# A two-layer perceiver: context rows normed on ScalarE and scaled on GpSimd, self attention scores by halves of the array, waits and copies moved

**Profile.** One profiled execution on the slowest core, in us unless ns is written; L12 is line 12 of the kernel. 1 busy time (PEld: TensorE's weight loads), 2 busy tenths in 40 slices (PEclk: granted clock), 3 DMA queues, 4 the chain that ended last, 5 costly groups with the idle time before them and its releaser, 6 DMA issues.

```text
span 2227.5 us, 38102 instructions
## 1 busy us (share of the span) xinstructions
PE 2117.4 (95%) x15104; PEld 1783.8 (80%) x15104; DVE 1567.6 (70%) x3214; ACT 866.7 (39%) x1709; POOL 602.3 (27%) x508
## 2 busy tenths in 40 slices
PE   6999999999999999999987989999999999999899
PEld 5998888888888898888875767777777777777778
DVE  6876667666677676776857787777877787867442
ACT  2334344343343433434424343434343434343320
POOL 5332224322243132431223232222222222220000
PEclk8999999999999999999999999999999999999999
DMA  7100011010110101100323122222222222221243
GB/s 227 39 27 32 20 39 39 20 39 20 39 39 20 38 21 39 33 26 20 98 62 115 57 62 66 76 76 75 65 74 65 77 76 77 76 77 39 87 136 129
DMA packets 95792, 135.88 MB, mean 61 GB/s; under 512 B 7361, under 2 KB 81025, under 8 KB 95617
## 3 DMA queue, kind: packets, MB, share of 16 engines
q1 hardware_dynamic: 95040, 132.91, 19.2%
q10 hardware_dynamic: 576, 0.54, 0.1%
HBM read 132.26 MB, written 1.18 MB: 60 GB/s over the span
## 4 chain that ended last, share of the span: by engine, by line
PE 78%; DVE 12%; ACT 5%; issue 4%; DVEq 0%; ACTq 0%
PE bank L1812 15%; PE bank L1839 15%; PE bank L2140 7%; PE bank L1822 5%; PE bank L2083 5%; PE bank L2101 4%; PE bank L2167 3%; PE bank L1785 3%; PE bank L2119 2%; DVE kcs L1360 1%; PE bank L1858 1%; PE bank L1851 1%; PE bank L2210 1%; PE bank L2444 1%; PE bank L2462 1%
## 5 line engine op out<-in xcount | busy, mean ns | idle before, releaser
L589 ACT ACTIVATE probT_high<-bank 128x512 fp32r<-128x512 f32 x256 | 139.2, 596 | 452.4 <-PE bank L1822 452.4
L1839 PE MATMUL bank<-probT_high,ctx_high 128*128 128x256 f32 x1024 | 295.8, 289 | 1.9 <-DVE probT_low L982 1.9
L1839 PE MATMUL bank<-probT_high,ctx_low 128*128 128x256 f32 x1024 | 288.2, 281 | 0.0
L1839 PE MATMUL bank<-probT_low,ctx_high 128*128 128x256 f32 x1024 | 288.1, 281 | 0.0
L447 POOL TENSOR_TENSOR ctx_high<-ctx_raw,ones 128x512 fp32r<-128x512 f32 x64 | 72.7, 1136 | 705.6 <-DVE stats_c L900 705.6
L2140 PE MATMUL bank<-probT,ctx_buf 128*128 128x256 f32 x1024 | 235.4, 383 | 10.8 <-DVE sm L1467 6.3
L2140 PEld LDWEIGHTS bank<-probT,ctx_buf 128*128 128x128 f32 x1024 | 193.7, 192 | 43.9 <-DVE sm L1467 9.3
L1812 PE MATMUL bank<-ctxT_high,qp_high 128*128 128x512 f32 x512 | 213.4, 417 | 5.2 <-DVE qp_low L928 5.2
L962 DVE TENSOR_REDUCE mx<-bank 128x1 f32<-128x1024 f32 x128 | 156.3, 1221 | 76.3 <-PE bank L1812 75.9
L514 POOL TENSOR_TENSOR ctxT_low<-xn,ctxT_high 128x512 fp32r<-128x512 f32 x64 | 80.1, 1284 | 463.2 <-ACT ctxT_high L690 463.2
L1812 PE MATMUL bank<-ctxT_high,qp_low 128*128 128x512 f32 x512 | 201.9, 394 | 0.0
(11 more groups left out here) (335 smaller groups left out, 4522.5 us busy)
## 6 DMA issues: line engine op xcount, KB each, us to landing
ctxT_raw<-in_ctx_T SPq DMA_DIRECT2D x16, 1024.0 KB, 5.1
ctx_raw<-in_ctx SPq DMA_DIRECT2D x16, 1024.0 KB, 5.5
xn<-in_ctx_T SPq DMA_DIRECT2D x16, 1024.0 KB, 5.1
big<-stats_rows SPq DMA_DIRECT2D x64, 256.0 KB, 6.0
ctx_buf<-in_ctx SPq DMA_DIRECT2D x16, 1024.0 KB, 5.5
big<-in_L_attn_Wq SPq DMA_DIRECT2D x8, 1024.0 KB, 5.1
big<-in_L_ffn_W SPq DMA_DIRECT2D x8, 1024.0 KB, 7.6
big<-in_L_attn_Wpost SPq DMA_DIRECT2D x7, 1024.0 KB, 5.5
```

Source lines behind the costliest of these rows:

```text
L589: act.activation(k.probT1[0][:, hf * 4:(hf + 1) * 4, pr * P:(pr + 1) * P], TP[hf].rearrange("p (c q) -> p c q", c=4), ACT.Copy).then_inc(k ...
L1839: m = pe.matmul(U[:, kk * 2 * P:(kk + 1) * 2 * P], k.ctx_hl[b][a][:, c, kk * P:(kk + 1) * P], k.probT1[p][:, c, :], start=c == 0 and a + p ...
```

**Timings so far.**

| | before |
|---|---|
| time, median of 3 runs | 2225.53 us (2221.14 to 2226.8) |
| time of the profiled execution | 2228.78 us |
| its span | 2227.5 us |
| TensorE (PE) busy | 2117.4 us, 95% |
| its weight loads (PEld) | 1783.8 us, 80% |
| VectorE (DVE) busy | 1567.6 us, 70% |
| ScalarE (ACT) busy | 866.7 us, 39% |
| GpSimd (POOL) busy | 602.3 us, 27% |
| chain that ended last | PE 78%, DVE 12%, ACT 5%, issue 4% |
| PE busy from 0 to 60 us | 38.38 us, DMA share 0.67 |
| PE busy from 110 to 1050 us | 921.54 us |
| PE busy from 1500 to 1700 us | 193.15 us; DVE 156.37, ACT 85.77, POOL 55.79 |

**Reference program.**

```python
x = x + L0_xattn(layernorm(x), ctx)      # 16 heads of 64, with biases
x = x + L0_attn(layernorm(x))            # compressed q and kv, rotary part, 16 heads of 16, causal
x = x + L0_ffn(layernorm(x))             # sqrt(real^2 + imag^2)
x = x + L1_xattn(ctx, layernorm(x))      # 8 heads of 64
x = x + L1_attn(layernorm(x))            # softmax, gelu, Wpost, residual
x = x + L1_ffn(layernorm(x))             # top-1 of 8 experts, 1024 hidden

def L1_xattn(x, latents):                # x is the context here
    xn = layer_norm(x, gamma_x, beta_x)  # (x - mean) * rsqrt(var + eps) * gamma + beta
    ln = layer_norm(latents, gamma_l, beta_l)
    k, v = split([xn, ln] @ Wkv)         # keys of the context are rotated
    return softmax(q @ k.T / 8) @ v @ Wo # q = ln @ Wq
```

**Patch.** Five things change. The norm of the context's rows in layer 1 goes from VectorE (`tensor_scalar` with mean and rstd) to ScalarE (`Identity` with a scale and a bias, for which VectorE turns the means into -mean x rstd once), and the product with gamma from VectorE to GpSimd. In layer 0's self attention each sequence's scores go to its own half of the output's partitions, with 64 columns of `qz2` as weights in place of 128. At the start the query's bias product comes behind the first scores and uses another bank. ScalarE's `transposed5` comes ahead of the exponentials of its step. TensorE's waits ahead of some self attention parts come after `average4`. Semaphores are renamed to fit; of the renaming nothing is shown.

```diff
 
+    def rows_scaled4(b):
+
+        for half in range(2):
+            pool.wait_ge(k.a_rows, 8 * T + 2 * b + half + 1)
+            part = k.ctx_buf[b % 2][:, half * KC // 2:(half + 1) * KC // 2, :]
+            pool.tensor_tensor(part, part, k.gb4[:, 0:1, :].broadcast_to([P, KC // 2, D]), ALU.mult).then_inc(k.g4_rows, 1)
+
     columns_normed4(0)
...
     masked_keys(T - 1)
+    rows_scaled4(0)
     columns_low4(1)
     columns_normed4(2)
+    rows_scaled4(1)
     columns_low4(2)
     columns_normed4(3)
+    rows_scaled4(2)
     pool.wait_ge(k.v3_x, T)
...
             columns_normed4(b + 1)
+        rows_scaled4(b)
 
...
         act.activation(k.qp1[q % 2][0][:, :, :], QP.rearrange("p (k n) -> p k n", k=KD),
-                       ACT.Copy).then_inc(k.a1_qhigh, 1)
+                       ACT.Copy).then_inc(k.a_rows, 1)
 
...
 
+    def rows_normed(b, half):
+
+        act.wait_ge(k.d_ctx[b % 2], 16 * (B // 2 + b // 2 + 1))
+        act.wait_ge(k.v4_stats, 3)
+        for c in range(half * KC // 2, (half + 1) * KC // 2):
+            at, row = b * KC + c, k.ctx_buf[b % 2][:, c, :]
+            m = act.activation(row, row, ACT.Identity, bias=k.mean_c[:, at:at + 1], scale=k.rstd_c[:, at:at + 1])
+        m.then_inc(k.a_rows, 1)
+
     def turned_queries(t, ps):
...
                 keys5(t - 1)
+            if t and n == 7:
+                transposed5(t - 1)
             exponentials4(q)
...
                 exponentials5(t - 1)
-            if t and n == 7:
-                transposed5(t - 1)
 
...
                 latent_keys(t + 1, TP[1])
+            if q == 0:
+                rows_normed(0, 0)
+            if n % 4 == 1:
+                rows_normed(b, 1)
+            if n % 4 == 3 and b + 1 < B:
+                rows_normed(b + 1, 0)
             if q >= 2:
...
 
-    def query_dot_bias(t):
+    def query_dot_bias(t, bank_=QP):
         dve.wait_ge(k.p1_qbk, t + 1)
-        ps = QP[0:S, 0:2 * BT * M1].rearrange("p (b m h) -> p b m h", b=BT, h=2)
+        ps = bank_[0:S, 0:2 * BT * M1].rearrange("p (b m h) -> p b m h", b=BT, h=2)
         if t == 0:
-            dve.tensor_copy(k.bqk1[:, :, :], QP[:, 2 * P:2 * P + 2 * M1].rearrange("p (m h) -> p m h", h=2)
+            dve.tensor_copy(k.bqk1[:, :, :], bank_[:, 2 * P:2 * P + 2 * M1].rearrange("p (m h) -> p m h", h=2)
                             ).then_inc(own.sem, 1)
...
         dve.tensor_copy(k.statsT4, QP[:, 0:2 * P].rearrange("p (n c) -> p n c", n=2)).then_inc(k.v4_stats, 1)
+        dve.scalar_tensor_tensor(k.mean_c[:, :], k.mean_c[:, :], -1.0, k.rstd_c[:, :], ALU.mult, ALU.mult).then_inc(k.v4_stats, 1)
 
...
         m.then_inc(k.v4_const, 1)
-
-    def rows_normed4(b, half):
-        dve.wait_ge(k.d_ctx[b % 2], 16 * (B // 2 + b // 2 + 1))
-        for c in range(half * KC // 2, (half + 1) * KC // 2):
-            at, row = b * KC + c, k.ctx_buf[b % 2][:, c, :]
-            m = dve.tensor_scalar(row, row, k.mean_c[:, at:at + 1], k.rstd_c[:, at:at + 1], ALU.subtract, ALU.mult)
-        m.then_inc(own.sem, 1)
-        own.next()
-
-    def rows_scaled4(b):
-
-        dve.wait_ge(own.sem, own.n)
-        for half in range(2):
-            part = k.ctx_buf[b % 2][:, half * KC // 2:(half + 1) * KC // 2, :]
-            dve.tensor_tensor(part, part, k.gb4[:, 0:1, :].broadcast_to([P, KC // 2, D]),
-                              ALU.mult).then_inc(k.v4_rows, 1)
 
...
     dve.wait_ge(k.d_wq1, 5 * 16)
+    queries(0)
+    query_low(0)
     bias_weights()
-    queries(0)
-    query_dot_bias(0)
-    query_low(0)
+    query_dot_bias(0, U)
     for half in range(2):
...
                 latents4_first(t + 1)
-            if q == 0:
-                rows_normed4(0, 0)
-            if m_ == 0:
-                rows_normed4(b, 1)
-            if m_ == 1:
-                rows_scaled4(b)
-            if m_ == 3 and b + 1 < B:
-                rows_normed4(b + 1, 0)
             if t < T - 1 and n == 3:
...
 
-    def query_dot_bias(t):
+    def query_dot_bias(t, ps=QP):
         pe.wait_ge(k.v1_xT, t + 1)
...
             pe.wait_ge(k.v1_bias, 1)
-            pe.matmul(QP[:, 2 * P:2 * P + 2 * M1], k.ones[:, :], k.bqbk1[:, :, :], start=True, stop=True)
+            pe.matmul(ps[:, 2 * P:2 * P + 2 * M1], k.ones[:, :], k.bqbk1[:, :, :], start=True, stop=True)
         for b in range(BT):
             for kk in range(KD):
-                m = pe.matmul(QP[0:S, 2 * b * M1:2 * (b + 1) * M1], k.xT1[:, kk, b * S:(b + 1) * S], k.wqbk1[:, kk, :],
+                m = pe.matmul(ps[0:S, 2 * b * M1:2 * (b + 1) * M1], k.xT1[:, kk, b * S:(b + 1) * S], k.wqbk1[:, kk, :],
                               start=kk == 0, stop=kk == KD - 1)
...
             mask_scores(TP[c], k.mask[:, :], 8)
+
+        for c in range(2):
             for b in range(BT):
-                m = pe.matmul(TP[c], k.qz2[:, c, b * S:b * S + P], k.km2[t][:, c, b, :, :], start=False,
-                              stop=b == BT - 1)
+                m = pe.matmul(TP[c][b * S:(b + 1) * S, :], k.qz2[:, c, 2 * b * S:(2 * b + 1) * S], k.km2[t][:, c, b, :, :],
+                              start=False, stop=True)
         m.then_inc(k.p2_S, 1)
...
     queries(0)
-    query_dot_bias(0)
     pe.wait_ge(k.d_wk1, 16)
-    pe.wait_ge(k.v1_qbk, 1)
     project(0)
...
             scores(q, 1)
+            if q == 0:
+                query_dot_bias(0, U)
 
...
         if s % 2 == 0 and kk == 0:
-            pe.wait_ge(k.v4_rows, 2 * b + 2)
+            pe.wait_ge(k.g4_rows, 2 * b + 2)
         for c in range(KC + 1):
...
 
-            if t >= 2 and n == 0:
-                pe.wait_ge(k.a5_gelu, t - 1)
             if t == 0 and n == 1:
...
                 pe.wait_ge(k.v5_x, t - 1)
-            if t == 0 and n == 3:
-                pe.wait_ge(k.v2_sub, T)
             if t and n == 4:
                 pe.wait_ge(k.a5_qkv, 3 * t - 1)
-            if t == 0 and n == 5:
-                pe.wait_ge(k.v2_oT, T)
-            if t and n == 5:
-                pe.wait_ge(k.v5_sub, t)
             if t == 0 and n == 7:
...
 
+            if t >= 2 and n == 0:
+                pe.wait_ge(k.a5_gelu, t - 1)
+            if t == 0 and n == 3:
+                pe.wait_ge(k.v2_sub, T)
+            if t == 0 and n == 5:
+                pe.wait_ge(k.v2_oT, T)
+            if t and n == 5:
+                pe.wait_ge(k.v5_sub, t)
             if t == 0 and n == 0:
...
```

More of the change, by code:

```diff
@@ L82, in semaphores @@
                                                   "x", "stats"))
-    k.a1_qhigh, k.a1_exp, k.a1_PThigh = (signal("a1_" + n) for n in ("qhigh", "exp", "PThigh"))
+    k.a1_exp, k.a1_PThigh = (signal("a1_" + n) for n in ("exp", "PThigh"))
+    k.a_rows = signal("a_rows")
     k.g_cT, k.g1_rows, k.v1_bias = signal("g_cT"), signal("g1_rows"), signal("v1_bias")
@@ L95, in semaphores @@
         signal(n) for n in ("v3_angle", "a3_trig", "p3_mm", "a3_sq", "v3_sum", "a3_root", "v3_x"))
-    k.d_g4, k.g4_made, k.g5_zero, k.v4_var, k.a4_sd, k.v4_rows = (
-        signal(n) for n in ("d_g4", "g4_made", "g5_zero", "v4_var", "a4_sd", "v4_rows"))
+    k.d_g4, k.g4_made, k.g5_zero, k.v4_var, k.a4_sd, k.g4_rows = (
+        signal(n) for n in ("d_g4", "g4_made", "g5_zero", "v4_var", "a4_sd", "g4_rows"))
     k.v4_xs, k.v4_xT, k.v4_q, k.p4_kl, k.a4_qkl, k.v4_const = (
@@ L925, in query_low @@
     def query_low(q):
-        dve.wait_ge(k.a1_qhigh, q + 1)
+        dve.wait_ge(k.a_rows, q + 1)
         high, low = k.qp1[q % 2]
```

**Estimate beforehand.** The prediction took TensorE, busy 95% of the span, as the bound. Its terms summed as 2225.5 - 18 - 12 - 3 = 2192.5 us; it forecast 2193 us, 8 in 10 between 2174 and 2211.

**Outcome.** New time over old: 0.985, so faster.

The changed kernel takes 2191.49 us (median of 4 runs, 2189.92 to 2193.19) where the kernel before, run beside it, takes 2225.94 us: the ratio is 0.985, with a 95% interval of 0.9833 to 0.9867, or 34.4 us less. The profiled execution has a span of 2188.6 us, 38.9 us under the span of before. That is 4.5 us more than the medians differ by: the profiled execution of before, at 2228.78 us, is slower than its median, and that of the changed kernel, at 2189.92 us, is faster than its own.

A forecast was written before the change was run, and what follows sets the result against it.

The forecast's parts named there:

- The term for layer 0's scores: Layer 0's self attention: 64-column products in both array halves save 15 of 30.4 us; 12 counted, since masks and loads stay.
- the one for layer 1: Layer 1's cross attention: row work off VectorE and reordered copy and waits cut TensorE's idle time; 18 us counted.
- the one for the start: Start: the query's bias product leaves the way to the first scores; 3 us counted as gained.
- an idle time of 10.7 us: Layer 1, TensorE ahead of the next tile's queries: read as ScalarE's smT copy queued behind an exponential.
- three waits of 29.5 us: Layer 1, TensorE's idle time: 12.5 us for probT, 10.7 ahead of the next tile's queries, 6.3 for sm.
- The discount: Layer 1: some of the 29.5 us of waits will only move, so 18 us are counted.
- the strongest reason for a slower kernel: Layer 1: ScalarE's four row norms delay TensorE, 77 us less overlap, GpSimd slows VectorE; about 2245 us; slower: chance 0.06.
- a row of 64-column products: Line 2150, ground for layer 0's term: products last 228 ns each, 512 occupy 21.9 us, so they run beside each other.
- a wait of 4.4 us for qp_low: Start: TensorE's wait taken to lie on the way to the first scores, ground for the 3 us.

**Why the prediction was right, and where its terms were not.**

The prediction was 2193 us and the kernel took 2191.49. The term for layer 0's scores held, the one for layer 1 was too small, and the one for the start had the wrong sign.

**Main cause.** Two parts of about equal size make up most of the 34.4 us: the place of one copy in ScalarE's queue, which saves some 13 us (12.9 and 14.5 in two runs), and layer 0's self attention scores by halves of the array, which save some 11. Then come the rows off VectorE with 8 us and TensorE's moved waits with 4 to 5; the new start costs about 1. The order of the first two is inside the error.

The copy first. TensorE can't begin the next tile's queries before ScalarE has copied its half of the transposed self attention weights (smT) out of PSUM. Before, that copy of 0.6 us stood behind the step's exponentials, which themselves waited for VectorE. The copy moved ahead alone, with all else as before, took the kernel from 2227.37 to 2214.47 us, 12.9 us less; put back alone in the changed kernel, it cost 14.5 us. In the middle of layer 1, where the granted clock is 1.00, it is 2.00 us per tile the one way (114.33 to 112.33) and 1.60 the other (112.76 to 111.16). ScalarE and TensorE in the kernel before, in the timeline from 1380 to 1395 us (start, length, engine; idle time before in brackets):

```profile
1384.62 0.69 ACT L715 ACTIVATE prob<-bank,few 128x512 f32<-128x512 f32 x1 [4.36 <-DVE few L1378]
...
1386.79 0.60 ACT L778 ACTIVATE smT<-bank 128x512 f32<-128x512 f32 x1
```
```profile
1387.48 2.02 PE L2052 MATMUL bank<-xT,w_q 128*128 128x128 f32 x16 [1.78 <-issue]
```

and the same place in the changed kernel, from 1366 to 1380 us:

```profile
1369.10 0.60 ACT L800 ACTIVATE smT<-bank 128x512 f32<-128x512 f32 x1 [2.75 <-PE bank L2207]
1370.72 0.69 ACT L737 ACTIVATE prob<-bank,few 128x512 f32<-128x512 f32 x1 [1.02 <-DVE few L1391]
```
```profile
1371.64 1.95 PE L2059 MATMUL bank<-xT,w_q 128*128 128x128 f32 x16
```

Before, ScalarE idles 4.36 us for the exponential's bias while the copy waits behind it, and TensorE starts 0.09 us after the copy ends. After, the copy runs in the gap ahead of the exponential, and TensorE has no idle time there. The prediction read an idle time of 10.7 us, whose releaser the trace did not name, as this copy. That was right.

**Layer 1 in all.** The prediction counted 18 us: three waits of 29.5 us that TensorE showed, less 11.5 for waits that would only move. The discount was near the mark. A wait of 4.5 us ahead of the last tile's average, which it had left out, went with the same copy; 7.9 us of the wait for probT stayed, and 7.5 us of new waits came. So the waits named fell from 34.0 to 15.4 us, 18.6 less. The time fell by more. In the middle of layer 1 a tile takes 111.16 us in place of 114.33, 3.17 us less, which makes 22 us over seven tiles and some 24 with what the last tile gained (4.5 - 2.3 = 2.2 us). Over five of these tiles TensorE's idle time falls from 20.3 to 7.7 us, and its busy time from 551.4 to 548.1 us as well, for the same products. The step that was mis-sized is to price the change by TensorE's listed waits alone; why its busy time falls with them is not shown.

**The rows off VectorE.** They pay 8.2 us, the second part of the change in layer 1 and the smaller one, although 119.4 us of VectorE's work moved. With the norm and the product with gamma back on VectorE, the kernel took 0.9887 of the time before in place of 0.985, and 112.31 us per tile in place of 111.16. TensorE then waited 21.3 us for the probT copy in place of 7.9, and no longer 5.2 us for ScalarE's `u`: 13.4 - 5.2 = 8.2. The prediction named the way that the 5.2 us arise, four row norms ahead of ScalarE's other copies, as the strongest reason for a slower kernel, with a price of up to 77 us. The wait is there, but only once per tile. ScalarE still waits 71 us in all for TensorE's averages ahead of its copies to `u`, so there was room for 2.1 us of norms at a time; that this is why the rest did not come is argued, not tested.

**TensorE's moved waits.** They pay 0.62 us per tile with the copy ahead and 0.64 with it back, 4 to 5 us in all; put back alone, they took the kernel to 2197.1 us, 5.6 us over.

**Layer 0's scores by halves of the array.** Predicted 12 us of a busy time of 30.4. The line's busy time fell by 14.6 us, from 30.1 to 15.5; from the first of these products to the last of the seventh tile the trace takes 840.9 us in place of 851.0, which makes 11.5 us for eight tiles, and with full-width scores again the kernel took 0.99 of the time before, 11.1 us more. TensorE is busy 98% of that stage, and about four fifths of the halved occupancy go into the time. The size was right, and its ground was thin: the prediction took it from a row of 64-column products of 228 ns each, of which 512 occupy 21.9 us. That is an overlap by a factor of five, more than two halves side by side can give, and full-width products overlap too (592 ns each, 470 ns apart). So that row did not show that halves double the rate; the changed kernel does. The Trainium skill, page "TensorEngine Tiling (Array Packing)", section Theoretical Speedup, gives a factor of up to 2 for a dimension of at most 64. The trace agrees: 592 ns for one product in both kernels, and half the busy time.

**The start.** Here the step failed. The prediction took 3 us off, since the query's bias product leaves the way to the first scores, and it named a wait of 4.4 us for qp_low there. But that wait stands behind the first scores, ahead of the first transposes; ahead of the scores it is 1.4 us in both kernels. Those scores do start earlier, at 21.85 us in place of 27.26, but the first transposes start at 41.18 us in place of 40.11. TensorE's waits in the first 110 us of the changed kernel:

```profile
PE bank L1827 <- DVE qp_low L956: 10.2, 1, 10.2
```

The chain of work that ended last, around it (start, length), in the kernel before:

```profile
32.13 1.24 DVE mx L962
```

and in the changed kernel:

```profile
29.31 0.58 PE bank L1802 x8
...
29.99 0.19 DVE bqk L980
...
30.57 0.04 DVE stats_c L928
30.61 0.30 issue
30.92 2.37 DVE stats_c L928 x7
33.28 1.14 DVE mx L990
```

The bias product now runs behind the scores and ends at about 29.9 us. VectorE's queue holds its copies first, then the context's statistics, and only then the maximum of the scores, which starts at 33.28 us by the chain (33.20 by the timeline); in the kernel before it started at 32.13. The 5.4 us gained ahead of the scores are lost in VectorE's order behind them, and the wait for qp_low grew from 4.4 to 10.2 us. The changed kernel and the five variants of it that keep the new start all show that wait of 10.2 us, and they reach layer 0's first self attention scores at 211.6 to 212.5 us; the kernel before and its variant with the copy ahead reach them at 211.1 and 211.4. So the start lost 0.2 to 1.4 us; it was not put back alone. The mistake was to take TensorE's start for the end of the path, and not to follow VectorE's queue to the next thing TensorE needs.

The sum came within 2 us of the measured time partly by luck: layer 1 gave some 6 us more than its 18, and the start lost about 1 us where 3 were counted as gained, so two errors of opposite sign nearly cancelled.

**What to carry to other kernels.**

When an engine idles with no releaser named, list the semaphores of that wait and ask which one's producer queues a short result behind a long one that itself waits. Moving such a copy took no engine's time, and here it was worth more (1.6 to 2.0 us per tile) than taking 119 us of work off VectorE (1.15 us per tile). Price work taken off a helper by the waits of the bounding engine that it ends, not by its own time, and take the listed waits as a lower bound (here they fell by 18.6 us and the stage by 24). Before crediting an earlier start, follow each other engine's queue to the next result that the bounding engine needs. And where medians can't tell two kernels apart, measure between the same two instructions in both traces, over a stretch with the same granted clock: here that told 0.6 us per tile from nothing, where the medians did not.

**What the runs showed of the hardware.**

VectorE did not get all of the 119.4 us back. Its busy time fell by 64.2 us only, and some of its small instructions grew. One on 128x2 elements takes 161 ns at the median in both kernels, but its longest went from 1240 to 2329 ns and its mean from 224 to 474; the mean of the 128x128 addition for the sums went from 380 to 588. Before and after:

```profile
L1378 DVE SCALAR_TENSOR_TENSOR few<-few x64: 160/161/1240, 1170.2 to 2069.5; 128x2 f32<-128x2 f32 x64
```
```profile
L1391 DVE SCALAR_TENSOR_TENSOR few<-few x64: 160/161/2329, 1159.5 to 2037.2; 128x2 f32<-128x2 f32 x64
```

In the timelines of VectorE and GpSimd in the changed kernel, 1386 to 1391 us:

```profile
1387.86 2.33 DVE L1391 SCALAR_TENSOR_TENSOR few<-few 128x2 f32<-128x2 f32 x1
```
```profile
1387.76 2.41 POOL L524 TENSOR_TENSOR ctx_buf<-ctx_buf,gb 128x1024 f32<-128x1024 f32 x1
```

The small instruction begins 0.1 us behind GpSimd's large one and ends with it, at 1390.2 us. The Trainium skill, page "SBUF — State Buffer", section "SBUF: two separate sides", says that VectorE, in an operation with two SBUF inputs, and GpSimd lock a shared pair of ports for a whole instruction and the other blocks. The trace agrees: the blocked time is that of the rest of GpSimd's instruction, not a share of it. So a product moved to GpSimd in pieces of 1024 columns can put a delay of over 2 us (2.33 in place of 0.16 measured here) into VectorE's chain ahead of the exponentials. What smaller pieces would give was not tried.

Products of 64 columns with different moving data, in the two column halves of the array, do run side by side at 512 columns each: 56 of them of 605 ns occupy 13.6 us, 243 ns each, where the full-width ones occupied 470.
